# PE turns a tile's exponentials before it makes the next tile's scores; exponentials over the copied scores, gate keys padded to 128, one buffer of turned exponentials

### What does this kernel compute?

```python
def _cope(q, sim, pos_emb):
    G = jax.nn.sigmoid(sim)
    P = jnp.flip(jnp.cumsum(jnp.flip(G, axis=-1), axis=-1), axis=-1)
    P = jnp.minimum(P, T_MAX - 1)
    P_floor = jnp.floor(P)
    P_ceil_i = jnp.ceil(P).astype(jnp.int32)
    P_floor_i = P_floor.astype(jnp.int32)
    E = jnp.einsum('bnc,ct->bnt', q, pos_emb)
    E_ceil = jnp.take_along_axis(E, P_ceil_i, axis=-1)
    E_floor = jnp.take_along_axis(E, P_floor_i, axis=-1)
    w = P - P_floor
    return w * E_ceil + (1.0 - w) * E_floor
...
    sim = jnp.einsum('bid,bjd->bij', q, k) * scale
    sim = sim + _cope(q, sim, pos_emb)
    attn = jax.nn.softmax(sim, axis=-1)
    out = jnp.einsum('bij,bjd->bid', attn, v)
    out = out.reshape(B, h, N, d).transpose(0, 2, 1, 3).reshape(B, N, h * d)
    return out @ Wout + b_out
```

### Which lines change?

TensorE now starts a slot with the products (every second slot) and the turning of the tile before, and only then makes the scores; ScalarE copies turned banks first, then the scores, then reads up to two of the slot's other banks, then takes the exponentials. Exponentials are written over the copied scores (`sx`), so `ex` is gone, and `exT` has one buffer instead of two. The gate matmuls take 128 keys (127 and 97 before). The jobs of the slots are moved about, ScalarE's check writes to `spare` instead of `rcT`, and VectorE puts the first half of a slot's hinges ahead of the maxima instead of one.

```diff
--- before.py
+++ after.py
@@ -559,7 +559,7 @@
         q = [sb(f"q{i}", [P, S]) for i in range(3)]
         k = [sb(f"k{i}", [P, S]) for i in range(2)]
         kg = sb("kgate", [P, TAIL])
-        klate = sb("klate", [P, DH + LATE])
+        klate = sb("klate", [P, P])
         v = [sb(f"values{i}", [P, T, P]) for i in range(3)]
         early, late = sb("early", [P, 2, S]), sb("late", [P, S])
         p2s = [sb(f"p2_{i}", [P, BLOCKS, 2 * T, PER]) for i in range(2)]
@@ -569,8 +569,8 @@
         seen = sb("seen", [P, 3, NPAIR])
         worst, lack = sb("worst", [P, 4]), sb("lack", [P, 1])
         sx = [sb(f"sx{e}", [P, S]) for e in range(2)]
-        ex = [sb(f"ex{e}", [P, S]) for e in range(2)]
-        exT = sb("exT", [P, 2, 2, T, 2 * P])
+        exT = sb("exT", [P, 2, T, 2 * P])
+        spare = sb("spare", [P, HB])
         nmx, ssum = sb("nmx", [P, 2, T, 2]), sb("ssum", [P, 2, T, 2])
         rc = sb("rc", [P, HALF_TILES, 2])
         rcT = sb("rcT", [P, HB])
@@ -600,19 +600,19 @@
             if 0 <= i < NPAIR:
                 jobs += [("T", i, 4 * t + x, "act") for x in range(4)]
             if t == 0:
-                jobs += [("PV", i - 1, 3, None)] + [("q", i + 2, h, "act") for h in range(2)]
+                jobs += [("bc", i - 1, 1, "act")] + [("q", i + 2, h, "act") for h in range(2)]
             elif t == 1:
-                jobs += [("bc", i - 1, 1, "act"), ("kt", i + 2, 0, "act")] + [("gate", i + 2, x, "act") for x in range(6)]
+                jobs += [("kt", i + 2, 0, "act"), ("V", i + 2, 0, "act")] + [("gate", i + 2, x, "act") for x in range(6)]
             elif t == 2:
-                jobs += [("PV", i, 0, None)] + [("out", i - 1, x, "dve") for x in (2, 3)] + [("P", i + 2, x, "act") for x in (0, 1)]
+                jobs += [("P", i + 2, x, "act") for x in (0, 1)] + [("out", i - 1, x, "dve") for x in (2, 3)]
             elif t == 3:
                 jobs += [("P", i + 2, x, "act") for x in (2, 3, 4, 5)]
             elif t == 4:
-                jobs += [("PV", i, 1, None), ("V", i + 2, 0, "act")]
+                jobs += [("bc", i, 0, "act"), ("V", i + 2, 1, "act")]
             elif t == 5:
-                jobs += [("bc", i, 0, "act")] + [("tab", i + 2, x, "act") for x in range(4)] + [("V", i + 2, 1, "act")]
+                jobs += [("tab", i + 2, x, "act") for x in range(4)]
             elif t == 6:
-                jobs += [("PV", i, 2, None)] + [("out", i, x, "dve") for x in (0, 1)]
+                jobs += [("out", i, x, "dve") for x in (0, 1)]
             else:
                 jobs += [("k", i + 2, h, "act") for h in range(2)]
             return [j for j in jobs if 0 <= j[1] < NPAIR]
@@ -715,7 +715,7 @@
                 w = take(j)
                 for i in range(4):
                     kt = 4 * h + i
-                    last = nc.tensor.transpose(w[:, i * P:(i + 1) * P], ex[e][:, kt * P:(kt + 1) * P], ident[:, :])
+                    last = nc.tensor.transpose(w[:, i * P:(i + 1) * P], sx[e][:, kt * P:(kt + 1) * P], ident[:, :])
                 full(j, last)
 
             def products(pair, c):
@@ -729,7 +729,7 @@
                 for kt in range(T):
                     for e in range(2):
                         at = slice(e * DH, (e + 1) * DH)
-                        last = nc.tensor.matmul(pv[at, half], v[pair % 3][:, kt, at], exT[:, e, c % 2, kt, :],
+                        last = nc.tensor.matmul(pv[at, half], v[pair % 3][:, kt, at], exT[:, e, kt, :],
                                                 start=(kt == 0), stop=(kt == T - 1))
                 last.then_inc(s_pv, 1)
 
@@ -779,10 +779,10 @@
                 if x < 4:
                     h, e = divmod(x, 2)
                     at = slice(e * DH, (e + 1) * DH)
-                    last = nc.tensor.matmul(w[0:EARLY, :], kg[at, 0:EARLY], q[pair % 3][at, h * HB:(h + 1) * HB], start=True, stop=True)
+                    last = nc.tensor.matmul(w[:, :], kg[at, 0:P], q[pair % 3][at, h * HB:(h + 1) * HB], start=True, stop=True)
                 else:
                     h = x - 4
-                    last = nc.tensor.matmul(w[0:DH + LATE, :], klate[:, :], q[pair % 3][:, h * HB:(h + 1) * HB], start=True, stop=True)
+                    last = nc.tensor.matmul(w[:, :], klate[:, :], q[pair % 3][:, h * HB:(h + 1) * HB], start=True, stop=True)
                 full(j, last)
 
             def sums(jA, jB):
@@ -841,15 +841,18 @@
 
             for i, t in slots:
                 n = i * T + t + 1
+                if t % 2 == 0 and 2 <= n < NPAIR * T + 2:
+                    products(*divmod((n - 1) // 2 - 1, QUARTERS))
+                jobs = turns(i, t)
+                for j in jobs:
+                    if j[0] == "T":
+                        turn_exps(j)
                 if 0 <= n < NPAIR * T:
                     scores(n)
-                jobs = turns(i, t)
                 for j in jobs:
                     kind, pair, x, _ = j
                     if kind == "T":
-                        turn_exps(j)
-                    elif kind == "PV":
-                        products(pair, x)
+                        continue
                     elif kind in ("q", "k"):
                         projection(j)
                     elif kind == "V":
@@ -886,26 +889,25 @@
                 _, pair, x, _ = j
                 t, e, h = x // 4, x // 2 % 2, x % 2
                 w = full(j)
-                quarter = 4 * pair + t // 2
-                if t % 2 == 0 and quarter >= 2:
-                    act.wait_ge(s_pv, quarter - 1)
-                nc.scalar.activation(exT[:, e, quarter % 2, 4 * h:4 * h + 4, t % 2 * P:(t % 2 + 1) * P],
+                quarter = QUARTERS * pair + t // 2
+                if t % 2 == 0 and quarter:
+                    act.wait_ge(s_pv, quarter)
+                nc.scalar.activation(exT[:, e, 4 * h:4 * h + 4, t % 2 * P:(t % 2 + 1) * P],
                                      w[:, :].rearrange("p (k q) -> p k q", k=4), ACT.Copy).then_inc(s_ra, 1)
 
-            def copies(n):
-
-                for e in range(2):
-                    act.wait_ge(s_S, 2 * n + e + 1)
-                    if n:
-                        act.wait_ge(s_exp, 2 * (n - 1) + e + 1)
-                    nc.scalar.activation(sx[e][:, :], score[e][:, :], ACT.Copy).then_inc(s_cp, 1)
+            def copy(n, e):
+
+                act.wait_ge(s_S, 2 * n + e + 1)
+                if n:
+                    act.wait_ge(s_ra, number("T", (n - 1) // T, 4 * ((n - 1) % T) + 2 * e + 1))
+                nc.scalar.activation(sx[e][:, :], score[e][:, :], ACT.Copy).then_inc(s_cp, 1)
 
             def exps(n):
 
                 pair, t = divmod(n, T)
                 for e in range(2):
                     act.wait_ge(s_max, 2 * n + e + 1)
-                    nc.scalar.activation(ex[e][:, :], sx[e][:, :], ACT.Exp, bias=nmx[:, pair % 2, t, e:e + 1],
+                    nc.scalar.activation(sx[e][:, :], sx[e][:, :], ACT.Exp, bias=nmx[:, pair % 2, t, e:e + 1],
                                          accum_out=ssum[:, pair % 2, t, e:e + 1]).then_inc(s_exp, 1)
 
             def keys(j):
@@ -951,12 +953,10 @@
             def check(pair):
 
                 act.wait_ge(s_ra, number("P", pair, 5))
-                if pair > 2:
-                    act.wait_ge(s_nrm, 2 * (pair - 2))
                 first = p2s[pair % 2][:, :, :, 0].rearrange("p a t -> p (a t)")
-                nc.scalar.activation(rcT[:, :], first, ACT.Relu, scale=-1.0, accum_out=seen[:, 0, pair:pair + 1]).then_inc(s_seen, 1)
+                nc.scalar.activation(spare[:, :], first, ACT.Relu, scale=-1.0, accum_out=seen[:, 0, pair:pair + 1]).then_inc(s_seen, 1)
                 act.wait_ge(s_seen, 2 * pair + 1)
-                nc.scalar.activation(rcT[:, 0:2 * T], p2s[pair % 2][:, BLOCKS - 1, :, PER - 1], ACT.Relu, bias=lack[:, :], scale=-1.0,
+                nc.scalar.activation(spare[:, 0:2 * T], p2s[pair % 2][:, BLOCKS - 1, :, PER - 1], ACT.Relu, bias=lack[:, :], scale=-1.0,
                                      accum_out=seen[:, 2, pair:pair + 1]).then_inc(s_seen, 1)
 
             def sums(j):
@@ -994,42 +994,48 @@
                 w = full(j)
                 if 2 * pair + h:
                     act.wait_ge(s_nrm, 2 * pair + h)
-                if h == 0:
-                    act.wait_ge(s_seen, 2 * min(pair + 3, NPAIR))
                 nc.scalar.activation(rcT[:, :], w[:, :], ACT.Copy).then_inc(s_ra, 1)
+
+            def other(j):
+
+                kind, pair, x, _ = j
...
             for i, t in slots:
                 jobs = [j for j in turns(i, t) if j[3] == "act"]
+                turned, others = [j for j in jobs if j[0] == "T"], [j for j in jobs if j[0] != "T"]
                 n = i * T + t + 1
-                if 0 <= n < NPAIR * T:
-                    copies(n)
-                for j in jobs:
-                    if j[0] == "T":
-                        turned_exps(j)
-                if 0 <= n < NPAIR * T:
+                more = 0 <= n < NPAIR * T
```

(50 more changed lines are left out.)

### What did one profiled run look like?

One profiled execution on the slowest core, in us unless ns is written; L12 is line 12 of the kernel. 1 busy time (PEld: TensorE's weight loads), 2 busy tenths in 40 slices (PEclk: granted clock), 3 DMA queues, 4 the chain that ended last, 5 costly groups with the idle time before them and its releaser, 6 DMA issues. The chain is left out here.

```text
span 4890.7 us, 53574 instructions
## 1 busy us (share of the span) xinstructions
PE 3810.4 (78%) x20680; PEld 2371.7 (48%) x20680; DVE 3632.8 (74%) x3376; ACT 2424.2 (50%) x4159; POOL 181.1 (4%) x212
## 2 busy tenths in 40 slices
PE   7998558888878888888788888887888876169992
PEld 3433335555545555555455555555455544146661
DVE  3667499999998999999989999999999994200002
ACT  3544236556555566555555665555556655011110
POOL 2000000000000000000000000000000000310005
PEclk9999779999989999999999999999899988589996
DMA  2000200000000000000000000000000000121113
GB/s 55 1 9 18 61 5 5 5 5 8 13 5 5 6 5 5 5 8 14 5 5 6 5 5 5 14 8 5 5 6 5 5 2 2 53 102 69 69 43 112
DMA packets 86667, 94.12 MB, mean 19 GB/s; under 512 B 19936, under 2 KB 75168, under 8 KB 86432
## 3 DMA queue, kind: packets, MB, share of 16 engines
q1 hardware_dynamic: 76576, 61.53, 4.1%
q0 software_dynamic: 9856, 29.37, 1.8%
HBM read 61.52 MB, written 29.36 MB: 19 GB/s over the span
## 5 line engine op out<-in xcount | busy, mean ns | idle before, releaser
L1085 DVE TENSOR_TENSOR f<-f,tmp 128x2480 f32<-128x2480 f32 (+21 forms) x736 | 1183.1, 1608 | 25.2
L1080 DVE SCALAR_TENSOR_TENSOR tmp<-p,tab 128x2480 f32<-128x2480 f32 (+21 forms) x736 | 1177.1, 1599 | 11.5
L1096 DVE TENSOR_REDUCE nmx<-sx 128x1 f32<-128x1024 f32 x512 | 600.4, 1214 | 271.0 <-ACT sx L901 265.6
L718 PE MATMUL bank<-ident,ex 128*128 128x128 f32 x4096 | 543.4, 276 | 279.3 <-ACT exT L892 265.8
L901 ACT ACTIVATE sx<-score 128x1024 f32<-128x1024 f32 x512 | 496.4, 1023 | 515.7 <-PE score L707 515.7
L908 ACT ACTIVATE ex<-sx,nmx 128x1024 f32<-128x1024 f32 x512 | 588.6, 1164 | 295.9 <-DVE nmx L1096 295.9
L718 PEld LDWEIGHTS bank<-ident,ex 128*128 128x128 f32 x4096 | 459.6, 141 | 336.3 <-issue 322.0
L704 PE MATMUL score<-k,q 64*128 64x512 f32 x2048 | 521.5, 628 | 63.2 <-DVE f L1085 63.2
L892 ACT ACTIVATE exT<-bank 128x512 f32<-128x512 f32 x1024 | 532.2, 626 | 6.5 <-PE bank L718 6.5
L732 PE MATMUL pv<-exT,values 128*64 128x256 f32 x4096 | 475.3, 385 | 4.0 <-DVE prod L1107 3.2
L732 PEld LDWEIGHTS pv<-exT,values 128*64 128x64 f32 x4096 | 285.9, 138 | 157.2 <-ACT exT L892 23.1
(11 more groups left out here) (171 smaller groups left out, 4265.1 us busy)
## 6 DMA issues: line engine op xcount, KB each, us to landing
w<-in_L_ffn_w SPq DMA_DIRECT2D x16, 1024.0 KB, 11.0
x<-sorted_rows SPq DMA_DIRECT2D x8, 1024.0 KB, 6.2
sorted_results<-y POOLq DMA_DIRECT2D x8, 1024.0 KB, 11.0
turned_rows<-hT SPq DMA_DIRECT2D x4, 1024.0 KB, 4.3
saved_rows<-rows SPq DMA_DIRECT2D x1, 4096.0 KB, 13.9
hT<-turned_rows SPq DMA_DIRECT2D x4, 1024.0 KB, 5.5
wqk<-in_L_attn_Wq SPq DMA_DIRECT2D x32, 128.0 KB, 2.2
wqk<-in_L_attn_Wkv SPq DMA_DIRECT2D x32, 128.0 KB, 2.4
```

The source lines that it names most:

```text
L718: last = nc.tensor.transpose(w[:, i * P:(i + 1) * P], ex[e][:, kt * P:(kt + 1) * P], ident[:, :])
L1080: chain.link(nc.vector.scalar_tensor_tensor(line.rearrange("p (c r) -> p c r", r=PER), p2[:, a0:a1, :, :].rearrange("p a t r -> p (a t) r" ...
L1085: last = nc.vector.tensor_tensor(part, part, line, ALU.add)
L1096: nc.vector.reduce_max(nmx[:, pair % 2, t, e:e + 1], sx[e][:, :], AX, negate=True).then_inc(s_max, 1)
```

### What were the times without the change?

| | us |
|---|---|
| median of three runs | 4899.79 (4890.18 to 4941.7) |
| the profiled execution: its own time | 4892.27 |
| its span | 4890.7 |
| VectorE (DVE) busy, whole span | 3632.8 (74%) |
| TensorE (PE) busy, whole span | 3810.4 (78%) |
| ScalarE (ACT) busy, whole span | 2424.2 (50%) |
| hinges, L1085 and L1080 | 1183.1 and 1177.1 |
| one maximum of 128 x 1024, L1096 (two a tile) | 1.214 |
| one exponential of 128 x 1024, L908 (two a tile) | 1.164 |
| one copy of scores of 128 x 1024, L901 (two a tile) | 1.023 |
| one copy of a turned bank, L892 (four a tile) | 0.626 |
| 16 matmuls that turn one tile, L718: twelve, then four | 1.47 and 0.63 |
| scores and position part of one tile, L704 and L707 | 1.99 and 0.83 |
| granted clock of TensorE, whole span | 0.90 |

### Faster or slower?

The kernel now needs 2.1% more time.

The kernel after takes 5015.1 us (median of 4 runs, 5010.53 to 5020.12) against 4907.42 us before: ratio 1.0211, 95% interval 1.0153 to 1.0269. It is 107.7 us slower.

The account below looks back on a forecast made before the run. The prediction took VectorE in the attention stage to bound the kernel. Its idle time was to fall from 9.5 to about 5.8 us a pair, 32 x 3.7 = 120 us less, giving 4780 us, range 4690 to 4870.

Parts of the forecast that it names:

- VectorE bounds the stage, and only its waits can be won or lost: Attention stage: VectorE busy 913.60 of 1000 us; its own work stays, so 32 pairs give back at most 250 us.
- Padding the keys to 128 makes the gates faster: Gate matmuls: 128 keys should shrink their 4.83 + 3.73 us, as scores 128 keys wide take 1.99 us.
- only three gates run ahead, and 4.3 us of wait stay behind them: Slot behind the gates: scores and first copy until 14.1 us, VectorE has 9.8 us of work, 4.3 us idle stay.
- the new chain (exponentials, turning, scores, copy): Other slots: about 6.4 us from exponentials to copy against 9 to 11 us of hinge work, so waits should vanish.
- The strongest way to the other side: Scores not ahead, ScalarE waits for two banks: 1 us in each of 256 slots, about 5040 us; slower by over 1%: 0.08.
- The forecast's own sum: VectorE's idle time over all slots: from 9.5 to about 5.8 us a pair, 32 x 3.7 = 120 us less.

### Why was the prediction wrong?

Forecast were 4780 us, faster, with 8% for slower by over 1%; measured were 5015.1 us, 2.1% slower. The main cause: after the change the copies of a tile's scores, which VectorE's maxima need, stand behind the products with the values and the turning of the last tile's exponentials. TensorE's order puts them there, and so does the shared tile, since a copy goes where those exponentials lie. So whatever is late on TensorE now delays VectorE, the busiest engine of this stage. Two things are late in every pair. In the slot behind the gate matmuls VectorE waits 7.66 us where it waited 4.55. In the first slot of the next pair's scores, where turning takes a bank whose output rows VectorE adds only behind its last hinges, it waits 2.78 us where it did not wait. TensorE's lower clock after a wait is a large part of both: 3.3 of the 7.66 us, by a run with matmuls put into that wait, and 2.2 of the 2.78 us. Two runs show the first place: with all gate banks read ahead of the exponentials the wait there was 0.38 us and the kernel took 4806.4 us; with two turned buffers and the products behind the scores it was 3.76 us and the kernel took 4812.7 us. Two bear on the second: with the rows added ahead of the last hinges the wait there was 0.8 us on average and the kernel took 4910.7 us, and with the products moved it was 0.56 us.

Point by point:

- *VectorE bounds the stage, and only its waits can be won or lost.* Right. Its busy time did not change (3632.8 and 3635.7 us), its waits for copied scores went from 7.9 to 11.3 us a pair, and 32 x 3.4 = 109 us is the measured loss of 107.7.
- *Padding the keys to 128 makes the gates faster.* This is the step that failed first. The 4.83 and 3.73 us of before were read as the price of 127 and 97 keys, by comparison with scores of 128; they were the lower clock (0.50 over both) after a wait of 7.55 us, which stood in the same row. With 127 and 97 keys put back the kernel took 5004.3 us (ratio 1.0209 against 1.0211), six instructions of 127 keys took 1.98 us with no wait ahead, and four behind a wait took 3.73 us at 97 keys and 3.78 at 128.
- *The gate keys come earlier, but only three gates run ahead, and 4.3 us of wait stay behind them.* The mechanism was right, the size of the late gates was not, and the wait was 7.66 us. Counted from the end of that slot's maxima, the last gates were to end at 4.8 us and ended at 7.2, the products at 8.5 and ended at 11.8, the scores' copy at 14.1 and came at 17.3. The difference is TensorE's clock: after the wait of 3.81 us ahead of the fourth gate the granted clock was 0.53 for 7.1 us. With other matmuls put into that wait the kernel took 4948.3 us, 67 us less; where they filled it nearly whole the clock stayed at 1.00, the last gates took 1.12 and 1.98 us instead of 1.69 and 3.78, and VectorE's wait was 4.36 us (so in eleven of 18 pairs), close to the forecast 4.3. The Trainium skill (TensorE: Matmul & The Clock Gate, section "What's actually happening") says the throttled state is the default, and activity releases it, with two levels, 1.2 and 2.4 GHz. This case's rows agree with the two levels: 0.50 over the late gates in the run with 127 and 97 keys, and 1.00 over the same gates in the run whose gate banks were read early.
- *In the other slots the new chain (exponentials, turning, scores, copy) has 6.4 us and the hinges 9 to 11, so their waits vanish.* This step failed too. From the end of one tile's maxima to the first copied scores of the next the other seven slots took 8.1 to 12.0 us. The waits of 1.99 and 1.38 us went, but 2.78, 0.66 and 0.23 us came, 3.67 us a pair or 117 us. The count left out the products, the ring of three banks and the clock. Turning takes a bank that held output rows, VectorE adds those only behind its last hinges, and TensorE waited 2.58 us for it. That wait alone costs little: with the products moved, turning came just as late behind the rows, but at the upper clock, and VectorE's wait fell by 2.2 us. While the scores stood ahead of the turning, the rows were added before the bank was wanted, and there was no such wait.
- *The strongest way to the other side: scores no longer run ahead, 1 us in each of 256 slots.* Named, at 5040 us, and given too small a chance; that the number came near is luck. The idle time is not spread over the slots: 10.4 of the 11.3 us of a pair lie in two of eight. And it is not TensorE's order of turning and scores as such: with the scores ahead again, and all else of the change kept, the kernel took 5021.1 us, since their copies wait for the turning in either order. That ScalarE waits for other banks ahead of the exponentials did no harm: with all gate banks read first they came 2.5 us later, and the kernel was 209 us faster. The one turned buffer forces the products ahead of the turning: ScalarE may not write the turned exponentials of the next two tiles before the products have read those of the last two.

The two misses, 7.66 - 4.3 = 3.4 us behind the gates and 3.7 us elsewhere, make 32 x 7.0 = 225 us of the 235 us between forecast and measurement. The forecast's own sum was also loose by a little: from 7.8 to 4.3 us is 3.5 us a pair and not 3.7. What each of the other parts of the change did alone (the moved jobs, the hinges split by half) is not shown, and the two fixes were not tried together.

### What carries over to other kernels?

When an engine's program is reordered so that its off-path work stands ahead of the step that feeds the bounding engine, count every wait of that work too: buffers taken from a ring, and who reads them last in which order. Sharing a tile between two stages, or halving a buffer, fixes such an order even where the program's text could be turned back. And before a long matmul is put down to its shape, look at the idle time ahead of it and at the granted clock: here a wait of 3.81 us cost some 3.3 us more in what followed, by comparison with the same instructions behind a filled wait.

### What did the runs show of the hardware?

- A wait of 3.81 us on TensorE was followed by 7.1 us at a granted clock of 0.53. Behind waits of 1.71 and 2.58 us with 0.66 us of work between them, the granted clock was 0.57 over the next 5.8 us, and the scores took 3.08 us against 1.99 elsewhere. With the gap of 3.81 us filled by matmuls of no use the clock stayed at 1.00 where 0.22 us of it were left and was 0.79 where 1.76 us were left, and the whole kernel took 67 us less, though another engine bounds it.
- Matmuls of 127 and of 128 keys over 64 rows and 512 columns take the same time, 1.98 us for six instructions at the upper clock, and 2.07 us for two behind a wait; those of 97 and of 128 keys over 128 rows take 3.73 and 3.78 us for four at the lower.
